# A fused embedding kernel: feature d on partition d div 8, and ten gathers per 256 time steps in place of 24

**Profile.** The page is one execution under the profiler, slowest core; times in us unless marked ns, Lnnn a source line. Parts: engine busy times, 40 slices in busy tenths (PEclk is TensorE's granted clock), DMA queues, the critical chain, the costliest instruction groups (busy, mean ns, idle before and its releaser), DMA issues.

```text
span 1063.1 us, 14744 instructions
## 1 busy us (share of the span) xinstructions
PE 958.6 (90%) x4658; PEld 467.8 (44%) x4658; DVE 705.6 (66%) x1549; ACT 457.3 (43%) x780; POOL 375.4 (35%) x492
## 2 busy tenths in 40 slices
PE   3285589989998999999999989999999999999998
PEld 2152344534453454445444534544454544444443
DVE  6978978686767657775867686577658544344332
ACT  3783453433534444344335344433443354445321
POOL 2899589390066008302900560083029000000000
PEclk9997599999999999999999999999999999999999
DMA  8740222322232232342222222323423222522422
GB/s 247 264 144 1 39 61 64 65 60 65 60 65 59 64 85 51 68 102 64 59 64 59 64 59 64 79 52 69 104 61 60 60 60 60 119 60 60 98 62 60
DMA packets 184548, 81.39 MB, mean 77 GB/s; under 512 B 171840, under 2 KB 175040, under 8 KB 184512
## 3 DMA queue, kind: packets, MB, share of 16 engines
q1 hardware_dynamic: 184512, 80.94, 32.1%
HBM read 18.00 MB, written 20.97 MB: 37 GB/s over the span
## 4 chain that ended last, share of the span: by engine, by line
PE 44%; DVE 29%; ACT 11%; issue 10%; DMA 3%; SPq 2%; DVEq 1%; ACTq 0%
PE psB L418 8%; PE psB L419 8%; PE psB L420 8%; PE psA L403 5%; PE psA L404 5%; PE psA L402 5%; DVE s L819 4%; ACT z L610 4%; DVE hrow L967 3%; DVE prod L811 3%; DVE ln L929 3%; PE psT L437 3%; DVE prod L807 3%; ACT z L686 2%; DMA h_rows_lo<-s_lo 2%
## 5 line engine op out<-in xcount | busy, mean ns | idle before, releaser
L402 PE MATMUL psA<-w_hi,s_hi 128*128 128x512 f16 x640 | 246.2, 385 | 3.7 <-DVE w_lo L789 3.7
L404 PE MATMUL psA<-w_hi,s_lo 128*128 128x512 f16 x640 | 245.9, 384 | 0.0
L403 PE MATMUL psA<-w_lo,s_hi 128*128 128x512 f16 x640 | 245.8, 384 | 0.0
L418 PE MATMUL psB<-w_hi,z_hi 128*128 128x512 f16 x624 | 237.5, 381 | 3.8 <-DVE w_lo L789 3.8
L420 PE MATMUL psB<-w_hi,z_lo 128*128 128x512 f16 x624 | 237.5, 381 | 0.0
L419 PE MATMUL psB<-w_lo,z_hi 128*128 128x512 f16 x624 | 237.5, 381 | 0.0
L580 ACT ACTIVATE s_hi<-s 128x256 f16<-128x256 f32 x160 | 66.4, 415 | 261.4 <-DVE s L819 259.7
L610 ACT ACTIVATE z<-hrow,row_mean 128x1024 f32<-128x1024 f32 x80 | 91.9, 1148 | 138.7 <-DVE row_mean L948 71.8
L1286 POOL TENSOR_TENSOR zg<-zp,ones 128x80 f32<-128x80 f32 x16 | 5.7, 358 | 386.2 <-PE psT L437 386.1
L955 DVE SCALAR_TENSOR_TENSOR hrow<-psB,ws,hrow 128x512 f32<-128x512 f32 x80 | 59.7, 746 | 59.0 <-PE psB L420 58.8
L404 PEld LDWEIGHTS psA<-w_hi,s_lo 128*128 128x128 f16 x640 | 63.3, 99 | 77.8 <-issue 4.1
(11 more groups left out here) (207 smaller groups left out, 1355.9 us busy)
## 6 DMA issues: line engine op xcount, KB each, us to landing
out<-hrow SPq DMA_DIRECT2D x39, 512.0 KB, 2.9
tok<-in_L_attn_weight SPq DMA_DIRECT2D x8, 512.0 KB, 6.9
tok<-in_L_ffn_w_ortho SPq DMA_DIRECT2D x6, 512.0 KB, 4.3
w_hi<-in_L_ffn_base_packed SPq DMA_DIRECT2D x1, 2048.0 KB, 10.3
s<-in_L_attn_mask SPq DMA_DIRECT2D x3, 512.0 KB, 8.1
z_parts<-in_L_attn_mask SPq DMA_DIRECT2D x3, 512.0 KB, 6.3
idx<-in_x_txt SPq DMA_DIRECT2D x8, 129.0 KB, 3.4
idx<-in_x_txt SPq DMA_DIRECT2D x8, 128.0 KB, 3.5
```

The source lines that it names most:

```text
L402: pe.matmul(psA[:, h, :], hi, wh, start=(k == 0), stop=False)
L403: pe.matmul(psA[:, h, :], hi, wl, start=False, stop=False)
L404: mm = pe.matmul(psA[:, h, :], lo, wh, start=False, stop=(k == KT - 1))
L418: pe.matmul(psB[:, h, :], z_cols[0][:, k, :], wh, start=(k == 0), stop=False)
```

**Timings so far.**

| what | value |
|---|---|
| time, median of 3 runs (lowest, highest) | 1062.53 us (1060.89, 1065.08) |
| the profiled execution: its time, its span | 1064.93 us, 1063.1 us |
| PE busy | 958.6 us (90%) |
| PEld busy | 467.8 us (44%) |
| DVE busy | 705.6 us (66%) |
| ACT busy | 457.3 us (43%) |
| POOL busy | 375.4 us (35%) |
| 160 to 500 us (340 us): PE, DVE busy | 324.34, 241.82 us |
| the chain that ended last: PE, DVE, ACT, issue | 44%, 29%, 11%, 10% |

**Task.**

```python
# tokens: an S4D convolution kernel of length 1024 per head
V = exp(dtA[:, :, None] * arange(1024)); K = 2 * einsum('chn,hnl->chl', Cc, V).real    # (8, 128, 1024)
# text: codebook rows (64 x 1024) by index (8 x 512), trigrams, a decayed running mean over time
chars = char_codebook[idx]
chars_m1, chars_m2 = chars one and two steps earlier, zero before the start
tri = chars * roll(chars_m1, 1, axis=-1) * roll(chars_m2, 2, axis=-1)
txt = decay_matrix(T, 0.95) @ (0.7 * tri + 0.3 * chars)                                # (8, 512, 1024)
h = concatenate([K, txt], axis=1)                                                      # (8, 640, 1024)
h = h + layernorm(h) @ (weight * block_mask).T
h = h + layernorm(h) @ (dequant(packed) * scales + ortho).T
```

**Patch.** Feature d stands on partition d div 8 of block d mod 8. A gather reads every eighth column of the codebook, so the features one and two to the left are the gathers of the two slots before: ten gathers of 258 columns serve the eight slots. ScalarE keeps each as a plain copy, the scale moves to VectorE's first product. The first layer's weights are transposed from every eighth column, and the copies to `hrow` read their input with a stride. The token parts are made with the powers in another order, the token group's products stand ahead of layer 2 instead of behind it, and three one-element norm steps take the form `tensor_scalar`.

```diff
-    LA = 7
+    LY = 3
+    GATHERS = KT + 2
...
-            def gather(q, d, par):
+            def gather(q, e, par):
...
-                after(pe, prod_ready, n)
-                pe.matmul(psG[:, 0, 0:CW], cb[:, 1 + d * P:1 + (d + 1) * P], hot[par][:, 1:CW + 1],
-                          start=True, stop=True)
-                pe.matmul(psG[:, 0, CW:2 * CW], cb[:, d * P:(d + 1) * P], hot[par][:, 0:CW],
-                          start=True, stop=True).then_inc(c12_done, 1)
-                after(pe, enc_ready, n)
-                pe.matmul(psG[:, 1, 0:CW], cb[:, 2 + d * P:2 + (d + 1) * P], hot[par][:, 2:CW + 2],
-                          start=True, stop=True).then_inc(c0_done, 1)
+                if e < 0:
+                    after(pe, enc_ready, KT * q)
+                else:
+                    pe.wait_ge(chars_ready, KT * q + min(e + 1, KT))
+                if e > 0:
+                    pe.wait_ge(prod_ready, KT * q + e)
+                if e > 1:
+                    pe.wait_ge(enc_ready, KT * q + e - 1)
+                features = cb[:, 2 + e:2 + e + KT * (P - 1) + 1:KT]
+                pe.matmul(psG[:, e % 2, 0:CW + 2], features, hot[par][:, 0:CW + 2],
+                          start=True, stop=True).then_inc(gathered, 1)
...
+                return rows[:, k:KT * (P - 1) + k + 1:KT] if l == 0 else rows[:, k * P:(k + 1) * P]
...
-                                              nat(half * 4 + u)[:, k * P:(k + 1) * P], ident[:, :])
+                                              columns_of(l, nat(half * 4 + u), k), ident[:, :])
...
+                        if s == 0 and j % 2 == 0:
+                            gather(q + 1, -2, par)
+                            gather(q + 1, -1, par)
+                        else:
+                            gather(q + 1, 4 * (j % 2) + s, par)
+
+                def late_slot(k):
+                    if k == 1 and kind == "text" and j % 2 == 0:
+                        gather(q + 1, 0, (j // 2 + 1) % 2)
...
+                group = group_of(g, j)
+                if group is not None:
+                    token_group(group)
                 if second:
                     layer2(i - 1, 0, (z_hi, z_lo))
-                group = group_of(g, j)
...
-                if group is not None:
-                    token_group(group)
...
-                act.wait_ge(c12_done, n + 1)
-                after(act, prod_ready, n)
-                act.activation(c1s[:, :], psG[:, 0, 0:CW], ACT.Identity, scale=cs[:, 8:9]).then_inc(c1_ready, 1)
+                act.wait_ge(gathered, GATHERS * q + e + 3)
...
+                act.activation(chars[:, (e + 2) % 3, :], psG[:, e % 2, 0:CW], ACT.Copy).then_inc(chars_ready, 1)
...
-                act.activation(hrow[j].rearrange("p (a b) -> p a b", a=KT), h_rows[0][:, :, j % 2, :], ACT.Identity,
+                act.activation(hrow[j].rearrange("p (b a) -> p b a", a=KT),
+                               h_rows[0][:, :, j % 2, :].rearrange("p a b -> p b a"), ACT.Identity,
...
-                dve.wait_ge(c1_ready, n + 1)
-                dve.tensor_tensor(prod[:, :], c1s[:, :], psG[:, 0, CW:2 * CW], ALU.mult).then_inc(prod_ready, 1)
+                dve.wait_ge(chars_ready, KT * q + min(d + 1, KT - 1) + 1)
+                after(dve, enc_ready, n)
+                dve.scalar_tensor_tensor(out=prod[:, :], in0=psG[:, (d - 1) % 2, 1:CW + 1], scalar=cs[:, 8:9],
+                                         in1=chars[:, d % 3, :], op0=ALU.mult, op1=ALU.mult)\
+                    .then_inc(prod_ready, 1)
...
-                dve.wait_ge(c0_done, n + 1)
-                dve.scalar_tensor_tensor(out=prod[:, :], in0=prod[:, :], scalar=cs[:, 9:10], in1=psG[:, 1, 0:CW],
-                                         op0=ALU.add, op1=ALU.mult).then_inc(enc_ready, 1)
+                if d < KT - 2:
+                    dve.wait_ge(chars_ready, KT * q + d + 3)
+                else:
+                    dve.wait_ge(gathered, GATHERS * q + d + 3)
+                dve.scalar_tensor_tensor(out=prod[:, :], in0=prod[:, :], scalar=cs[:, 9:10],
+                                         in1=psG[:, d % 2, 2:CW + 2], op0=ALU.add, op1=ALU.mult)\
+                    .then_inc(enc_ready, 1)
...
-                dve.scalar_tensor_tensor(out=w[:, 2:3], in0=w[:, 1:2], scalar=w[:, 1:2], in1=w[:, 0:1],
-                                         op0=ALU.mult, op1=ALU.mult).then_inc(s, 1)
+                dve.tensor_scalar(w[:, 2:3], w[:, 1:2], w[:, 1:2], w[:, 0:1], ALU.mult, ALU.mult).then_inc(s, 1)
...
-                dve.scalar_tensor_tensor(out=w[:, 3:4], in0=w[:, 2:3], scalar=1.5, in1=w[:, 1:2],
-                                         op0=ALU.add, op1=ALU.mult).then_inc(s, 1)
+                dve.tensor_scalar(w[:, 3:4], w[:, 2:3], 1.5, w[:, 1:2], ALU.add, ALU.mult).then_inc(s, 1)
...
-                    dve.tensor_tensor(w[:, 4:5], w[:, 3:4], scale_col, ALU.mult).then_inc(s, 1)
+                    dve.tensor_scalar(w[:, 4:5], w[:, 3:4], scale_col, None, ALU.mult).then_inc(s, 1)
...
-                    dve.tensor_tensor(w[:, 4:5], w[:, 3:4], row_mean[1][:, 0:1], ALU.mult).then_inc(s, 1)
+                    dve.tensor_scalar(w[:, 4:5], w[:, 3:4], row_mean[1][:, 0:1], None, ALU.mult).then_inc(s, 1)
...
-                rows = hrow[j].rearrange("p (a b) -> p a b", a=KT)
-                dve.scalar_tensor_tensor(out=rows, in0=h_rows[1][:, :, j % 2, :], scalar=rowscale[:, col:col + 1],
+                rows = hrow[j].rearrange("p (b a) -> p b a", a=KT)
+                low_rows = h_rows[1][:, :, j % 2, :].rearrange("p a b -> p b a")
+                dve.scalar_tensor_tensor(out=rows, in0=low_rows, scalar=rowscale[:, col:col + 1],
...
-                for l in range(LA):
-                    w = 2 ** l
+                for l in range(LY, LOGS):
+                    w = 2 ** (l - LY)
...
-                for l in range(LA, LOGS):
-                    w = CH * 2 ** (l - LA)
+                for l in range(LY):
+                    w = CH * 2 ** l
```

More of the change, by code:

```diff
@@ L92, in fusion_kernel @@
         ones = sb("ones", [P, P], F32)
-        blocks = sb("blocks", [P, P], F32)
         decay = sb("decay", [P, CW], F32)
+        chars = sb("chars", [P, 3, CW], F32)
         cb = sb("cb", [P, D + 2], F16)
@@ L99, in fusion_kernel @@
         hot = [sb(f"hot{n}", [P, CW + 2], F16) for n in range(2)]
-        c1s = sb("c1s", [P, CW], F32)
         prod = sb("prod", [P, CW], F32)
@@ L131, in fusion_kernel @@
         zp = sb("zp", [P, 2, LOGS, H2], F32)
+        blocks = zp[:, 0, 0:2, :].rearrange("p a b -> p (a b)")
         psT = ps("psT", [P, 2, HD], F32)
@@ L190, in fusion_kernel @@
         w_lo = [sem("w1_lo_ready"), sem("w2_lo_ready")]
-        hot_ready, c12_done, c0_done = sem("hot_ready"), sem("c12_done"), sem("c0_done")
-        c1_ready, prod_ready, enc_ready, scanned = (
-            sem(n) for n in ("c1_ready", "prod_ready", "enc_ready", "scanned"))
+        hot_ready, gathered, chars_ready = sem("hot_ready"), sem("gathered"), sem("chars_ready")
+        prod_ready, enc_ready, scanned = (sem(n) for n in ("prod_ready", "enc_ready", "scanned"))
         hi_ready, lo_ready, tok_copied = sem("hi_ready"), sem("lo_ready"), sem("tok_copied")
@@ L381, in spread_sum @@
                 pe.matmul(bank[:, 0, 0:KT], ones[:, :], cols, start=True, stop=True).then_inc(sum_spread, 1)
-            def gather(q, d, par):
-                n = KT * q + d
-                if d == 0:
+            def gather(q, e, par):
+                if e == -2:
                     pe.wait_ge(hot_ready, q + 1)
-                after(pe, prod_ready, n)
-                pe.matmul(psG[:, 0, 0:CW], cb[:, 1 + d * P:1 + (d + 1) * P], hot[par][:, 1:CW + 1],
-                          start=True, stop=True)
-                pe.matmul(psG[:, 0, CW:2 * CW], cb[:, d * P:(d + 1) * P], hot[par][:, 0:CW],
-                          start=True, stop=True).then_inc(c12_done, 1)
-                after(pe, enc_ready, n)
-                pe.matmul(psG[:, 1, 0:CW], cb[:, 2 + d * P:2 + (d + 1) * P], hot[par][:, 2:CW + 2],
-                          start=True, stop=True).then_inc(c0_done, 1)
+                if e < 0:
[9 more added lines that the diff above has]
+                          start=True, stop=True).then_inc(gathered, 1)
             def product1(j, h, k):
@@ L406, in product1, with layer1 @@
                     mm.then_inc(l1_done, 1)
-            def layer1(q, i, j, h):
+            def layer1(q, i, j, h, between=lambda k: None):
                 after(pe, h1_ready, 2 * (i - 1) + h + 1)
                 for k in range(KT):
+                    between(k)
                     if j % 2 == 0 and h == 0:
@@ L441, in token_group, with columns_of @@
                         mm.then_inc(kmm_done, 1)
+            def columns_of(l, rows, k):
+                return rows[:, k:KT * (P - 1) + k + 1:KT] if l == 0 else rows[:, k * P:(k + 1) * P]
             def turn_weights(l, nat, before, product):
@@ L489, in _ @@
             pe.wait_ge(cb_ready, 2)
```

(38 more changed lines are left out.)

**After the run.** Run time went up by 0.55%.

The changed kernel takes 1069.45 us (median of 6 runs, 1066.50 to 1070.84) against 1063.45 us for the kernel before, run beside it (1060.37 to 1065.19): a ratio of 1.0055, 95% interval 1.0033 to 1.0078. It is slower by half a per cent. The forecast was 1032 us, 1010 to 1056.

A forecast was written before the change was run, and what follows sets the result against it. The prediction took TensorE to set the time in the steady part: 1062.5 - 23 (gathers) - 10 (waits for VectorE's first product) + 3 (strided row copies) = 1032 us, between 1010 and 1056 us, with 0.87 for faster.

The forecast's parts named there:

- most of this hides; I charge 3 us: Row copies on ScalarE and VectorE: strided reads add 1 to 1.5 us per tile on each engine, 3 us charged in all.
- Ten of the 26.8 us of waits were to be saved: Gathers waiting for VectorE's first product, 160 to 830 us: VectorE reaches it sooner, saving 10 of 26.8 us.
- 29 us of VectorE's time: One-element norm step on VectorE: 80 x 0.36 us are stalls, most of which the form with only one tensor should escape.
- Moving the token group changes no amount of work: Token group's new place: claimed to change no amount of work, with no term in the sum.
- 210 fewer of them are 23 us: Gathers on TensorE: 15 x 14 = 210 removed gathers count, at 0.11 us each, 23 us off the path.
- The forecast's way to the other side: Row copies more than double, VectorE sets the tile, 40 tiles lose about 1 us each; near 1070 us; slower given 0.08.

**Why the prediction was wrong.**

**The main cause.** Writing feature d to partition d div 8 makes the two copies that bring the transposed rows back read with a stride of 512 bytes. They went from 1.14 to 2.08 us on ScalarE and from 1.44 to 2.13 us on VectorE, and this cost 33 us: with both copies read contiguously (the residual's features then in another order) and all else of the change kept, the kernel took 1036.09 us instead of 1069.45. The kernel before with these two strided copies alone took 1092.88 us instead of 1063.08. The Trainium skill, "Advanced Engine Details and Errata", section SBUF Cachelines, says that lines there are 16 bytes wide and that an access pattern that goes to another line with each element pays a penalty. The trace agrees, by a factor of 1.82 on ScalarE (2077 against 1142 ns).

**The step that failed most: "most of this hides; I charge 3 us".** The forecast took it that the slower copies hide behind TensorE's products and cost 3 us in all; they cost 33. Their own size was seen rightly: at most 1 to 1.5 us more per tile on each engine were allowed for, and it was 0.94 and 0.69 us. What was wrong is that a tile of over 20 us of TensorE's work would hide them. It weighed the delay against the whole tile. But the copies stand one behind the other in a chain, rows land - ScalarE's copy - VectorE's copy - mean, square, norm - residual, and VectorE's program puts the first product of the next slot behind that residual, while the gather one slot later, in the middle of the tile, waits for this product. The slack is that of this chain. In the tiles where a gather already waits, 26.8 us of waits in the kernel before, it is nothing, and there the delay is paid almost in full: in one such tile the two copies took 4.10 us from the start of the first to the end of the second against 2.46 with contiguous reads, 1.64 us more, and the gather waited 3.03 us against 1.48. In all TensorE waited 41.6 us between 160 and 830 us in the changed kernel, and 26.0 with contiguous copies.

**What multiplied it.** Behind a wait of 1.84 us TensorE's products ran 0.43 us apart instead of 0.22 for several products; behind the same wait at 1.25 us, in the kernel with contiguous copies, they did not. Between 160 and 840 us the trace of the changed kernel has ten such stretches at the lower of the clock's two levels, that of the kernel before three, and that with contiguous copies one. The granted clock from 160 to 830 us was 0.97 and 0.98 against 0.99 and 1.00 with contiguous copies. In granted time that is 340 x 0.02 + 330 x 0.02 = 13 us, as rounded as these shares are. With the 16 us of waits it makes up most of the 34 us between the two spans. The forecast priced waits at their length alone. The length alone does not tell which wait costs the clock, though: in the kernel before, a wait of 2.49 us that ended at 324.71 us left it up, and one of 2.01 us that ended at 715.63 us did not. Its windows around the two (the granted clock is the third number from the end):

```profile
324.00:330.00 6.00, 5.16 (x25) 2.40 (x26) 5.10 (x10) 2.21 (x4) 5.45 (x8) 1.00 0.68 173
715.00:721.00 6.00, 5.25 (x18) 2.17 (x19) 5.10 (x10) 2.23 (x4) 5.45 (x8) 0.72 0.68 175
```

**Ten of the 26.8 us of waits were to be saved: none were.** The forecast had VectorE reach the product that a gather waits for sooner, because a one-element norm step of 526 ns would lose its stalls, 29 us of VectorE's time. The step did fall to 273 ns, 20 us in all, and with the three steps like it the time went from 85.9 to 56.1 us, so that the sum of about 29 us came out partly by luck. But with contiguous copies and everything else of the change in place 26.0 us of waits are left. The stalls moved: in the tile of the 1.25 us wait just named VectorE's row copy took 2.85 us and the low-part subtraction (two tensors from on-chip memory) 1.92 us, where their medians are 1.28 and 0.42, and over the whole run of the changed kernel that subtraction grew from 465 to 525 ns on average while the norm steps shrank. The traces show GpSimd beside these stalls: in the kernel before the step took 656 ns on average from 160 to 830 us and 220 in the last 233 us, where GpSimd runs nothing, and each of the 20 of its 80 runs that took over 320 ns ends within 21 ns of the end of a GpSimd instruction. The Trainium skill, "GPSIMD Engine Reference", section Specifications, says that GpSimd shares its interfaces to on-chip memory with VectorE and names contention with VectorE's instructions that have two inputs there. That agrees with the step, which lost half its time when it gave up its second tensor. No run here took the norm steps alone, so their own worth stays open.

**"Moving the token group changes no amount of work" was true and missed 5 us.** The change puts the token group's products ahead of layer 2 instead of behind it. With the group behind layer 2 again the changed kernel took 1074.68 us in place of 1069.45, and with contiguous copies 1041.12 against 1036.09 us. In both, the gathers waited some 4 us longer for ScalarE's kept copy of an earlier gather (6.5 us against 2.4 and 2.1, from 160 to 830 us).

**What held.** A gather takes 0.11 us of TensorE as before, and 210 fewer of them are 23 us by that count; without the token group's move and with contiguous copies the kernel was 22 us faster than before. That 22 us holds the norm steps and the kept copies too, so it agrees with the count and does not prove it. The sum with these terms, 1063 - 23 for the gathers, nothing for the waits, - 5 for the token group, + 33 for the copies, is 1068 us against 1069.45; the last two are differences between runs of this same kernel, so only the 23 is tested by it. The forecast's way to the other side named the right place, the two row copies, and nearly the right time (1070 us), but for another reason, and that is luck: the copies did not more than double, and VectorE did not become the engine that sets a tile. It was busy 243.13 of 340 us, 72%, and 71% before. With ScalarE's copy alone made contiguous, on an engine that is 43% busy (145.14 of 340 us), 10.9 us came back, and with VectorE's alone 20.8; each wait that changed did so by about what the copies ahead of it took. It was the length of the chain through both engines and not the load of one.

**What to carry to other kernels.**

Before a layout change, follow the strided reader through its consumers in program order to the next instruction that the busiest engine waits for; the slack is that of the chain up to there, not a whole tile, and the waits that the profile already shows there say that it is zero. Look also whether the products behind such waits run at the lower clock level, and price a longer wait with the products behind it as well: here that was 13 us beside 16 us of longer waits. A layout that saves 23 us on the matmul engine can be paid back by two copies of 1024 elements that are each less than a microsecond longer.

**What was not expected of the hardware.**

A read of 1024 f16 elements at a stride of 512 bytes, with a contiguous write, took 1.82 times the contiguous one on ScalarE (2077 against 1142 ns) and about 1.55 times on VectorE (medians 1994 against 1283 ns, where the second input and the output stayed contiguous). The weight load of a gather that takes every eighth f16 column, 16 bytes apart, took 143 ns at the median against 98 ns, and none of that showed: the product behind a gather still started 0.11 us after it. A `tensor_scalar` on one element took 273 ns with two scalars from memory and 214 ns with one (medians); before, the form with two tensors and a scalar from memory took 220 ns and those with two tensors alone 159. Undisturbed, the new forms are the slower ones, so their gain is in the stalls alone: a mean of 273 against 526 ns for the first step.
